# Issuing all four loads of a finished place ahead of one store, in a two-layer image kernel

### Which function is being tuned?

```python
# layer 0: Haar wavelet, depthwise 3x3 and inverse wavelet on 64 channels; all 256: batch norm, SiLU
x = x + _L0_conv_ref(_gn(x), ...)        # silu(y * scale + shift), y = cat(wavelet part, other 192)
# layer 1: one 256 x 256 matrix over the channels of every pixel
W = softplus(P) * mask + 1e-3 * eye
x = x + einsum('oi,bihw->bohw', W, _gn(x))
```

### What was edited?

After the fourth result of a place, all four loads are issued ahead of that result's store; the three stores that follow have no load between them. Before, two loads stood ahead of that store and one ahead of each of the next two. Which loads are made, their order, their bytes and their destinations stay as they were.

```diff
-LOADS_AT = (1, 1, 0, 2)
+LOADS_AT = (0, 0, 0, 4)
```

### What does the profiler show before the change?

One profiled execution on the slowest core, in us unless ns is written; L12 is line 12 of the kernel. 1 busy time (PEld: TensorE's weight loads), 2 busy tenths in 40 slices (PEclk: granted clock), 3 DMA queues, 4 the chain that ended last, 5 costly groups with the idle time before them and its releaser, 6 DMA issues.

```text
span 2367.4 us, 35074 instructions
## 1 busy us (share of the span) xinstructions
PE 1928.2 (81%) x8608; PEld 856.0 (36%) x8608; DVE 1879.0 (79%) x4299; ACT 1703.9 (72%) x2398; POOL 1381.6 (58%) x1574
## 2 busy tenths in 40 slices
PE   0009889798898979899798888879888997979999
PEld 0004333343343434344343333334333343433454
DVE  6878888888888888888888887888888888888500
ACT  1757868687786768778686776868778687878833
POOL 4857656584765648466574855657476565847100
PEclk9999999899998989899898999989899998989999
DMA  7306857576685757667575676757667575766434
GB/s 299 142 0 214 293 209 271 196 267 230 233 292 198 263 202 250 246 241 271 207 269 213 242 257 224 258 200 280 239 233 276 216 269 209 284 223 242 171 147 151
DMA packets 214176, 540.28 MB, mean 228 GB/s; under 512 B 16448, under 2 KB 17344, under 8 KB 213952
## 3 DMA queue, kind: packets, MB, share of 16 engines
q1 hardware_dynamic: 213952, 537.84, 62.7%
HBM read 269.34 MB, written 268.44 MB: 227 GB/s over the span
## 4 chain that ended last, share of the span: by engine, by line
PE 35%; DVE 31%; DMA 11%; issue 9%; ACT 4%; POOLq 4%; DVEq 2%; POOL 2%; SPq 1%; ACTq 0%
PE mm L316 35%; DMA xs<-in_x 9%; DVE bnst L570 9%; DVE xs L640 7%; POOLq L451 3%; DVE stage L648 3%; DVE sm L532 3%; ACT silu L385 2%; DVEq L608 2%; DVE cpad L581 2%; POOL lv L452 2%; DVE st L609 1%; DVE lhs L678 1%; ACT junk L359 1%; DVE silu L535 1%
## 5 line engine op out<-in xcount | busy, mean ns | idle before, releaser
L316 PE MATMUL mm<-xs,lhs 64*128 64x512 f32 x8192 | 1881.6, 614 | 64.1 <-DVE stage L648 38.9
L316 PEld LDWEIGHTS mm<-xs,lhs 64*128 64x128 f32 x8192 | 811.5, 193 | 1061.2 <-issue 906.8
L640 DVE SCALAR_TENSOR_TENSOR xs<-xs,silu 128x1024 f32<-128x1024 f32 x512 | 617.6, 1213 | 147.2 <-ACT silu L385 113.7
L570 DVE BATCH_NORM_STATS2 bnst<-xs 128x6 f32<-128x512 f32 x1024 | 636.8, 680 | 55.1 <-DMA xs<-in_x 54.3
L455 POOL TENSOR_TENSOR u<-u,lv 128x512 f32<-128x512 f32 x512 | 650.3, 1270 | 42.7
L351 ACT ACTIVATE stage<-mm,bias 128x1024 f32<-128x1024 f32 x377 | 415.4, 1105 | 312.4 <-PE mm L316 279.5
L385 ACT ACTIVATE silu<-xs,pas_b,pas_s 128x1024 f32<-128x1024 f32 x384 | 457.2, 1199 | 246.5 <-DVE pas_b L633 134.7
L359 ACT ACTIVATE junk<-xs 128x1024 bf16<-128x1024 f32 x512 | 537.1, 1049 | 15.5 <-DVE xs L640 4.8
L452 POOL TENSOR_SCALAR lv<-cpad,cn 128x512 f32<-128x512 f32 x512 | 354.5, 692 | 89.1 <-issue 89.1
L486 POOL TENSOR_SCALAR lv<-xs,cn 128x512 f32<-128x512 f32 x128 | 89.6, 700 | 427.4 <-DMA xs<-in_x 293.6
L382 ACT ACTIVATE silu<-u,acts 128x256 f32<-128x256 f32 x512 | 259.1, 556 | 55.3 <-POOL u L462 54.5
(11 more groups left out here) (63 smaller groups left out, 347.5 us busy)
## 6 DMA issues: line engine op xcount, KB each, us to landing
xs<-in_x SPq DMA_DIRECT2D x512, 512.0 KB, 5.0
out_x<-stage SPq DMA_DIRECT2D x512, 512.0 KB, 3.3
stage<-in_P_t SPq DMA_DIRECT2D x1, 256.0 KB, 6.5
stage<-in_mask_t SPq DMA_DIRECT2D x1, 256.0 KB, 6.7
stage<-in_eye_t SPq DMA_DIRECT2D x1, 256.0 KB, 7.5
cn<-in_params SPq DMA_DIRECT2D x1, 111.0 KB, 6.3
```

The source lines that it names most:

```text
L316: last = pe.matmul(mm[m][:, bank * HALF:(bank + 1) * HALF], lhs[lanes, g, out_columns(g, m)], xs[lanes, slot(g, q, wrap), h * HALF:(h + 1) ...
L570: last = dve.bn_stats(bnst[:, g % 2, 2 * q + h, :], chunk_of(g, q, wrap)[:, h * HALF:(h + 1) * HALF])
L640: dve.scalar_tensor_tensor(out=x1, in0=x1, scalar=1.0, in1=silu[:, (i % 2) * CHUNK:(i % 2 + 1) * CHUNK], op0=ALU.mult, op1=ALU.add, accum_ ...
```

### How fast was the old version?

| | |
|---|---|
| time, median of three runs | 2382.44 us |
| the profiled execution, its own time | 2369.27 us |
| its span | 2367.4 us |
| busy: TensorE / VectorE / ScalarE / GpSimd | 81% / 79% / 72% / 58% |
| DMA: share of 16 engines' span, mean rate, busiest of 40 slices | 62.7%, 228 GB/s, 299 GB/s |
| chain of waits, by engine | PE 35%, DVE 31%, DMA 11%, issue 9%, ACT 4% |
| chain of waits, by line, first five | PE mm 35%, DMA into xs 9%, DVE bnst 9%, DVE xs 7%, POOL queue 3% |
| loads / stores | 512 / 512, each 512 KB, median 5.0 us / 3.3 us from issue to landing |

### What happened to the run time?

Change in run time: +1.0%.

The changed kernel takes 2405.22 us (median of 20 runs, 2380.61 to 2419.83), against 2379.55 us for the kernel before (20 runs, 2370.69 to 2389.30). The ratio is 1.010, with a 95% interval of 1.0081 to 1.012: slower by 25.7 us.

What follows compares the result with a forecast made beforehand. Neither TensorE (81% busy) nor VectorE (79%) bounds alone; the chain of waits passes between matmuls, VectorE and input transfers. Loss 4.5 less gain 3 is 1.5 us per image, 22 us over 15 images: about 2405 us, range 2350 to 2455.

Steps and rivals of the forecast that it cites:

- The store would land 3.5 us later: SyncE's in-order queue: two more 512 KB loads in front of the finished place's store add 3.5 us, estimated at 299 GB/s.
- ScalarE would begin to wait too, and the two PSUM buffers absorb part: ScalarE, evicting at most other places, should begin waiting for stores at some; PSUM buffers absorb part; 4.5 us lost per image.
- little margin: The store already held up an eviction by 2.87 us; VectorE's 43.8 us of store waits should grow up to 3.5 us per image.
- 3 us per image back from earlier loads: VectorE's statistics: third and fourth loads come earlier; of 3.4 us per image waited for loads, 3 us is recovered.
- 2 to 3 us forecast: VectorE's last statistics of an image: with two stores out of its way, the fourth load comes some 2 to 3 us earlier.
- The loss of 4.5 us per image: Evictions on VectorE and ScalarE: later stores make them wait longer, counted as 4.5 us lost per image.
- The way to the other side: Evictions absorb later stores, VectorE and GpSimd gain from earlier loads, 3 us per image: 2340 us; chance of faster 0.28.

### Why was the prediction right?

**The main cause.** The change made the kernel 1.0% slower (25.7 us) because the finished place's store now lands behind four loads in the same queue, and evictions wait for the stage buffers that those stores hold. With four stage slots in place of two, so that no eviction waits for a store, the same four-loads-at-once order took 2335.47 us, a ratio of 0.9853 to the kernel before, where with two slots it was 1.010. The waits for the stage buffers thus cost 2.5% (1.010 / 0.9853 = 1.025; 2.0 to 3.0% by the ends of the two intervals), about 58 us of 2335.47 us, or 3.9 us for each of 15 images. Two things differ in the kernels with four slots besides the number of slots: results are bf16 and are sent twice. With the loads as before that pair of changes moved nothing (ratio 0.999, interval 0.9971 to 1.0009), and an eviction took the same, 1106 ns on ScalarE and 1282 ns on VectorE (1105 and 1282 before).

**The store would land 3.5 us later: right.** The eviction that waits for the finished place's store began 7.1 us after the first load's issue before the change and 10.5 us after it since, 3.4 us more; its wait grew from 2.87 to 6.28 us. The estimate had been two transfers of 512 KB at the rate of the busiest slice. The landings in the trace show the same: before, the place's first two loads landed 3.5 and 5.8 us after the first issue and its store at 7.1 us; after, the four loads landed at 3.4, 5.2, 7.6 and 8.9 us and the store at 10.5 us. The two more loads took 3.7 us (5.2 to 8.9). That the store was issued 1.1 us later (2.34 us after the first load, not 1.26) is no cost of its own here: it was in the queue before the first of the four had landed (3.4 us). The Trainium skill, "DMA: Bandwidth & Descriptors", section "Queues, rings and completion order", says that on each DMA engine the descriptors of one ring are consumed in ring order. This case agrees: in this place the five transfers landed in the order of their issue, and from its own issue the store took 8.16 us, where behind two loads it had taken 5.8 us. No run put loads and stores on two queues, so what of this is the queue's order and what the shared rate of the DMA engines was not separated.

**ScalarE would begin to wait too, and the two PSUM buffers absorb part: right, but its share was set too low.** ScalarE waited already in the kernel before; its waits for stores went from 22 times and 29.8 us to 60 times and 99.0 us, VectorE's from 16 times and 43.8 us to 25 times and 104.1 us. ScalarE's grew by more (69.2 us, VectorE's 60.3 us), where the forecast had put up to 3.5 of the 4.5 us per image on VectorE. What the buffers absorb is seen on TensorE. These are its timelines (start us, us, tiles, count) around the eviction that waited 2.87 us before, and 6.28 us after:

```profile
1212.78 22.48 PE L316 MATMUL mm<-xs,lhs 64*128 64x512 f32 x104
```

```profile
1239.48 14.33 PE L316 MATMUL mm<-xs,lhs 64*128 64x512 f32 x66
1255.58 6.71 PE L316 MATMUL mm<-xs,lhs 64*128 64x512 f32 x30 [1.77 <-DVE stage L648]
```

Before, the matmuls run on through VectorE's wait (it ended at 1224.98 us). After, they stop for 1.77 us.

**That the store had "little margin" in the kernel before: too strict.** The prediction took the 43.8 us that VectorE waited for stores as a sign that a further delay falls on the path. Four slots with the loads as before took away all 73.6 us of such waits, on both engines, and the time stayed where it was (2369.95 us, ratio 0.999). The evictions only waited for TensorE in their place, 70.6 us more. The kernel before had slack for the delay it had, and the change went past it: on TensorE 76.1 us more of waiting for evictions came of the 129.5 us more of waiting for stores. The sum of the waits alone does not tell: with the third and fourth load put ahead of the next store instead, evictions waited 183.6 us for stores, but TensorE waited only 15.5 us more for evictions (50.9 to 66.4) and 14.7 us less for VectorE's statistics, and the kernel took 2380.41 us, 0.26% more than before.

**3 us per image back from earlier loads: right in kind, somewhat high.** With four stage slots, four loads at once gained 34.5 us (2369.95 to 2335.47), 2.3 us for each of 15 images. VectorE's wait for loads fell by 48.1 us there and TensorE's wait for VectorE's statistics by 50.0 us, so not all of it reached the end. The forecast had counted VectorE alone; GpSimd's wait for loads fell too, by 68.2 us, and how much of the gain is owed to it stays open. In the kernel with two slots the fourth load came 2.6 us sooner (8.6 us after the first issue, 11.2 before), inside the 2 to 3 us forecast.

**The loss of 4.5 us per image** measured 3.9 us (3.1 to 4.7 us by the 2.0 to 3.0% above). Both terms were a little high, by 0.6 and 0.7 us, and their difference was 1.6 us where 1.5 us had been forecast. That the kernel took 2405.22 us where 2405 us had been forecast is thus in part luck: the two errors cancel, and the kernel before took 2379.55 us in the longer measurement, not the 2382.44 us that the sum began from, so the forecast rise was 22 us and the measured one 25.7 us. The split into loss and gain takes the gain from the kernels with four slots; with two slots it was not measured by itself.

**The way to the other side**, a faster kernel because evictions absorb the later stores and the loads pay, at 2340 us, is what happened once the stage had four slots: 2335.47 us. With two slots the evictions could not absorb it.

**Where the 39.0 us of the two profiled spans are.** The ends of matmuls are modelled in the trace, but their starts are not. The distances between the starts of the 8192 matmuls add up to 39.2 us more after the change. Ahead of the first matmul of a result, where TensorE waits for an eviction, they grew by 71.9 us; behind the small matmuls of the statistics they fell by 53.2 us; inside the results they grew by 14.0 us, and elsewhere by 6.5 us. So the loss stands where evictions are waited for and the gain where statistics are. Inside the results the mean distance at the upper clock level was 0.20 us in both kernels, but 274 of the 7392 starts fell into stretches at the lower level (1.2 GHz), where it was 0.37 to 0.38 us, against 225 before. The mean granted clock of the whole span was no lower (0.955, before 0.949), so it does not show this. Why more of them fell there stays open.

### What carries over to other kernels?

Where loads and stores share one queue, as here, issuing a load earlier also lands the store behind it later, here by 3.4 us for two loads of 512 KB; price both, and look at how many buffers stand between a store and the next write of its buffer. If earlier loads gain where they are waited for, give the stage more slots first: here the same order of loads was 1.0% slower with two slots and 1.5% faster with four. A wait for a store in the profile is not yet a cost: all 73.6 us of them went at no gain, because the engines that waited then waited for TensorE instead. What it costs shows in what TensorE waits, for evictions and for statistics.

### What did the runs show of the hardware that was not expected?

Two transfers of 512 bytes, ahead of one store per place, made the kernel 0.5% slower (2386.56 us against 2374.61 us). They took 0.82 us of SyncE's issue time, and with it the next load was issued 2.86 us after the place's first, not 1.87 us. Waits for stores fell in that run (73.6 to 60.2 us) and waits for loads grew (54.3 to 68.5 us), so it looks as if that microsecond cost by the loads; no run isolated it. Four loads of 512 KB took 2.03 us to issue, two 0.94 us, a single one 0.33 us in the kernel before: issuing the 512 bytes, at 0.41 us each, was no quicker than issuing 512 KB.
